# ScalarE instead of SyncE issues the weight loads of a graph-attention kernel's outer projections

## The edit

The loads of the next blocks in rounds 0 to 3 move from SyncE to ScalarE. ScalarE issues the first three after it has seen the bias ready; after it has taken unit `u` out of PSUM it issues the load behind block `u + 3`, and in every third unit those behind `u + 2` and `u + 3`. It waits for `w_lo` of the block first, and does not wait for `mm_done`. SyncE issues only the transposes in these rounds, and no longer waits for the splits of blocks that TensorE transposes. From round 4 on the order is as before.

```diff
+        outer = [(w, i) for w in (wq, wk, wv) for i in range(2)]
+        inner_w = [(w, i) for i in range(2) for w, _ in inner]
...
             def turn(it, k):
                 u = 6 * it + k
-                sp.wait_ge(w_lo, u + 1)
                 if on_pe(it, k, it < 4):
                     return
+                sp.wait_ge(w_lo, u + 1)
                 sp.wait_ge(mm_done, u - 2)
...
             for it in range(8):
                 for k in range(6):
                     turn(it, k)
-                    if it < 3:
-                        load(k, outer[k], 2 * it + 2)
-                    elif it < 7:
+                    if it < 4:
+                        continue
+                    if it < 7:
                         load(k, inner_w[k], 2 * it - 6)
...
+            def next_load(it, k):
+
+                w, i = outer[k] if it < 3 else inner_w[k]
+                act.wait_ge(w_lo, 6 * it + k + 1)
+                act.dma_start(raw[k][:], rows(w)[i + (2 * it + 2 if it < 3 else 0)]).then_inc(raw_in[k], 16)
+
             act.wait_ge(bias_ready, 1)
+            for k in range(3):
+                next_load(0, k)
             def outer_round(it):
                 for k in range(6):
                     w_ahead(it, k, True)
...
                     act.activation(ybuf[k % 2][:], acc_bank[k % 2][:, 0:N], ACT.Identity, bias=b, scale=W_BACK
                                    ).then_inc(y_ready, 1)
+                    if k % 3 == 0 and 6 * it + k:
+                        next_load(it, k + 2)
+                    if k % 3 != 2 and 6 * it + k + 3 < 24:
+                        next_load(it if k < 3 else it + 1, (k + 3) % 6)
```

More of the change, by code:

```diff
@@ L443, in _ @@
                 sp.dma_start(x[:, t, :], x_d[P * t:P * (t + 1), :]).then_inc(x_in[t], 16)
-            outer = [(w, i) for w in (wq, wk, wv) for i in range(2)]
-            inner_w = [(w, i) for i in range(2) for w, _ in inner]
             for k, (w, i) in enumerate(outer):
```

## What the kernel has to compute

```python
xn = layernorm(x)
q = xn @ wq.T + bq            # outer projections: three weights of 1024 x 1024
k = xn @ wk.T + bk
v = xn @ wv.T + bv
q2 = (q @ wiq.T + biq)...     # inner projections, then 16 heads of attention with an edge mask
k2 = (k @ wik.T + bik)...
v2 = (v @ wiv.T + biv)...
x = x + attention(q2, k2, v2, mask) @ wo.T + bo
x = x + routed_ffn(layernorm(x))      # 4 of 8 experts can be chosen, top 2
```

## Where the time went without the edit

| what | value |
|---|---|
| median of three runs | 511.22 us (509.47 to 512.78) |
| profiled execution: its own time, its span | 512.55 us, 510.8 us |
| TensorE matmul busy, share of the span | 484.8 us, 95% |
| VectorE, ScalarE busy | 363.7 us (71%), 274.8 us (54%) |
| granted TensorE clock, mean | 0.995 |
| matmuls of the outer stage and of two inner projections (line 772, xt_hi operand) | 98.2 us, 317 ns each, 4.2 us idle before them |
| weight loads, 512 KB each | wq 5.2, wk 4.2, wv 4.8 us from issue to landing (medians) |
| DMA transposes, first 215 us | 30, 5.0 us from issue to landing (median) |
| DMA queue of SyncE, first 215 us | 41.61 MB, 79.9% of the 16 DMA engines |
| DMA queue of ScalarE, first 215 us | 0.69 MB, 1.1% |

### Its profile

How to read it: one execution, slowest core, us unless ns; L and a number is a source line. 1 busy time by engine, 2 the same in 40 slices (tenths; PEclk the granted TensorE clock), 3 DMA queues, 4 the chain that set the end, 5 groups by cost and what they waited for, 6 DMA issues and landing times.

```text
span 510.8 us, 12147 instructions
## 1 busy us (share of the span) xinstructions
PE 484.8 (95%) x4680; PEld 373.6 (73%) x4680; DVE 363.7 (71%) x813; ACT 274.8 (54%) x484; POOL 108.2 (21%) x142
## 2 busy tenths in 40 slices
PE   7998999999999999999997999978999999999997
PEld 7765566665767776776777998746888887788783
DVE  6599686435477777777777648889766775767787
ACT  3653344444687777777777403433655554655451
POOL 6026777720101010010033000231020000300200
PEclk9999899999999999999999999999999999999999
DMA  7779888997999787776787972478889877997943
GB/s 285 267 171 201 213 171 205 217 247 192 256 260 227 175 189 176 180 197 161 183 215 151 187 155 82 115 223 246 243 223 275 254 210 252 305 284 213 281 142 124
DMA packets 160952, 106.64 MB, mean 209 GB/s; under 512 B 104644, under 2 KB 145892, under 8 KB 160904
## 3 DMA queue, kind: packets, MB, share of 16 engines
q1 hardware_dynamic: 154400, 91.76, 71.2%
q0 software_dynamic: 5024, 10.78, 6.7%
q10 hardware_dynamic: 1480, 3.44, 2.0%
HBM read 74.22 MB, written 7.10 MB: 159 GB/s over the span
## 4 chain that ended last, share of the span: by engine, by line
PE 56%; DVE 21%; issue 9%; ACT 7%; DMA 5%; SPq 1%; ACTq 0%; DVEq 0%; POOL 0%
PE bank L772 20%; PE bank L1144 13%; PE bank L1158 7%; PE bank L971 6%; DMA w<-xn 4%; DVE xn L1598 2%; DVE w L1825 2%; PE bank L896 2%; ACT xn L1265 2%; DVE pt L1578 1%; PE bank L914 1%; PE bank L746 1%; ACT y L1352 1%; PE bank L1206 1%; PE bank L802 1%
## 5 line engine op out<-in xcount | busy, mean ns | idle before, releaser
L772 PE MATMUL bank<-xt_hi,w 128*128 128x384 f16 (+1 forms) x416 | 98.2, 317 | 4.2 <-DMA w<-xn 4.2
L1144 PE MATMUL bank<-xn,w 128*128 128x224 f16 x800 | 95.2, 259 | 2.6 <-DVE kt_hi L2065 1.4
L1144 PEld LDWEIGHTS bank<-xn,w 128*128 128x128 f16 x800 | 76.7, 98 | 4.8 <-DVE w L1825 2.2
L1825 DVE SCALAR_TENSOR_TENSOR w<-raw,w 128x1024 f16<-128x1024 f32 x45 | 54.8, 1222 | 17.0 <-ACT w L1409 16.9
L772 PE MATMUL bank<-xt_lo,w 128*128 128x384 f16 (+1 forms) x208 | 64.7, 317 | 0.0
L1409 ACT ACTIVATE w<-raw 128x1024 f16<-128x1024 f32 x45 | 47.1, 1053 | 32.3 <-PE bank L1144 30.4
L1598 DVE SCALAR_TENSOR_TENSOR xn<-raw,xn 128x1024 f16<-128x1024 f32 x44 | 53.8, 1223 | 10.4 <-ACT xn L1265 9.9
L772 PEld LDWEIGHTS bank<-xt_hi,w 128*128 128x128 f16 x416 | 40.1, 99 | 28.3 <-DMA w<-xn 4.8
L674 POOL DMA_INDIRECT edge_mask<-val,place x48 | 50.4, 1050 | 21.0 <-issue 12.5
L1265 ACT ACTIVATE xn<-raw 128x1024 f16<-128x1024 f32 x44 | 46.5, 1056 | 2.5 <-DMA w<-xn 2.1
L1329 ACT ACTIVATE probs<-masked,negmax 128x384 f32<-128x384 f32 x48 | 29.5, 615 | 22.2 <-DVE negmax L1729 20.7
(11 more groups left out here) (269 smaller groups left out, 988.5 us busy)
## 6 DMA issues: line engine op xcount, KB each, us to landing
raw<-in_L_ffn_w SPq DMA_DIRECT2D x62, 512.0 KB, 5.2
raw<-in_L_gnn_wq SPq DMA_DIRECT2D x8, 512.0 KB, 5.2
raw<-in_L_gnn_wk SPq DMA_DIRECT2D x8, 512.0 KB, 4.2
raw<-in_L_gnn_wv SPq DMA_DIRECT2D x8, 512.0 KB, 4.8
raw<-in_L_gnn_wiq SPq DMA_DIRECT2D x8, 512.0 KB, 4.5
raw<-in_L_gnn_wik SPq DMA_DIRECT2D x8, 512.0 KB, 4.4
raw<-in_L_gnn_wiv SPq DMA_DIRECT2D x8, 512.0 KB, 3.8
raw<-in_L_gnn_wo SPq DMA_DIRECT2D x8, 512.0 KB, 4.2
```

The lines of the kernel that those rows point to most:

```text
L772: mm = pe.matmul(acc, w[wi][:, k, :], act[ai][:, k, :], start=(k == 0 and wi == 0 and ai == 0), stop=(k == KD - 1 and wi == 1))
L1144: mm = pe.matmul(bank[which][:, 0:CAP], w[wi][:, k, :], xe[ai][:, k, :], start=(k == 0 and wi == 0 and ai == 0), stop=(k == KD - 1 and wi ...
L1825: dve.scalar_tensor_tensor(out=wb[b][1][:].rearrange("p k c -> p (k c)"), in0=raw[slot][:], scalar=W_SCALE, in1=wb[b][0][:].rearrange("p k ...
```

## A guess before measuring

The prediction took TensorE to bound the outer stage: 511.2 us, less 1.5 us of waits won back, plus 0.5 us for a stall in round 0, gave about 510.2 us, range 504.5 to 517 us.

## Measured

Run time went up by 4.2%.

The changed kernel took 534.85 us (median of four runs, 528.95 to 540.91) against 510.95 us of the kernel before in the same comparison: a ratio of 1.042, 95% interval 1.036 to 1.048, so some 4% slower. The profiled execution took 533.59 us with a span of 531.8 us, 21.0 us longer than the span before.

The account below looks back on a forecast made before the run.

Parts of the forecast that it names:

- TensorE bounds the stage: Outer stage: TensorE is the limit, busy for all 24.00 us between 64 and 88 us.
- its 4.2 us of waiting: First 215 us: TensorE's whole wait for transposed weights, the most that SyncE's order can cost.
- the transpose's 2.8 us of slack: Outer stage: 7.8 us from issue to need less a 5.0 us landing; a load beside it eats most.
- 1 to 2 us come back: Outer stage: the longest wait, from 44 to 64 us, shrinks but stays; 1 to 2 of 4.2 us are won.
- the 7.8 us from issue to need: Outer stage: a transpose goes out when a unit ends and is needed two products later, 2 x 3.90 us.
- The median landing of 5.0 us: Time a transpose was taken to need to land, leaving 2.8 us of the 7.8 us.
- the three waits that I counted: First 215 us: TensorE's waits for transposed weights, 4.2 us together, the longest 2.9 us.
- ScalarE's issue of loads hides: Rounds 0 to 3: ScalarE pays some 0.58 us a load, hidden within a period of 3.90 us.
- its new waits for VectorE cost 0.5 us in round 0: ScalarE's waits for VectorE's split bite only in round 0, off the path; 0.5 us added for a stall.
- The 2.3 us a period: ScalarE's work for two activations, a split and a load, set against 3.90 us.
- The way to the other side: Outer stage: earlier paired loads, or held issue, cost half a microsecond on some 16 units, about 519 us; slower 0.17.

Follow-up runs that it names:

- the run made of them: Changed kernel with loads on SyncE's queue, one a unit, a unit later, SyncE also waiting for unit 23 before the inner stage's first transpose: 518.06 us, ratio 1.0129.

## Afterwards

### Why the prediction was wrong

**The main cause.** The outer stage lost its time to transposes that ran beside bulk loads of another queue: TensorE waited 17.1 us for transposed weights instead of 4.2. With both on SyncE's queue a transpose and a load go mostly one after the other. With the loads on ScalarE's, two loads of 512 KB go out at the moment of a transpose in six of twelve cases, as at 86.58 us, the first 30 ns before it and the second 0.3 us behind it: they take the DMA engines first, and what is left of them runs interleaved with the transpose. From issue to its first packet a transpose of the outer stage took 2.0 us on average before, and 4.0 us after the change. The packets of these first 12 transposes (those of 256 bytes, 2048 to a transpose) give, from first to last packet, beside what bulk traffic the other queues moved meanwhile:

```
transpose          1    2    3    4    5    6    7    8    9   10   11   12   mean
before, us       3.6  3.0  4.6  2.4  2.7  3.7  2.5  3.0  2.3  3.3  2.5  4.2   3.1
  other queues KB  0    0    0    0    0    0    0    0    0    0    0  432     36
changed, us      4.9  4.7  3.6  2.7  1.9  5.9  3.1  8.4  4.5  4.9  3.3  9.6   4.8
  other queues KB 244 632  384  100    0  140  412  608  376  616  456  656    385
```

Those beside more than 600 KB took 4.7 to 9.6 us; in the kernel before, where only the last had company, the mean was 3.1 us. (A transpose that takes longer also sees more bytes go by, so the table alone does not say which makes which.) From issue to landing, by the semaphore events of the trace, the twelve took 4.8 to 10.5 us before, 5.7 in the median, and 6.3 to 13.6 after the change, 9.7 in the median (where an event is missing in the trace, at least so much). The six that held up the chain to the end took 8.9 to 13.6 us. Both sides lose: between 91 and 98 us of the changed kernel (busy tenths and GB/s in 40 slices, the two queues' shares, and the load's landing)

```profile
DMA  3777799994397699989999999989999999999999
GB/s 29 54 54 78 37 79 70 221 92 61 101 126 154 208 271 265 224 244 208 161 147 160 180 66 64 63 44 48 28 40 189 70 66 69 70 72 37 64 258 343
...
q1 hardware_dynamic: 1158, 0.29, 74.2%
q10 hardware_dynamic: 151, 0.55, 39.2%
...
raw<-in_L_gnn_wv ACTq DMA_DIRECT2D x1, 512.0 KB, 10.9
```

the engines are busy and move often under 80 GB/s; the load beside the transpose needs 10.9 us, where wv loads had a median of 4.8 before. SyncE feels it too: issuing a transpose held it 3.4 us in the median before and at most 5.2, after the change 4.7 and at most 10.3.

**What shows it.** With the loads left on ScalarE, at the same points and with the same waits, and cut to an eighth of their bytes, TensorE waited 2.5 us instead of 17.1 and the inner stage began 3.0 us earlier than before. So it is the bytes of the loads in flight, not their issue or ScalarE's waits. With the 24 loads at the same places of the program but on SyncE's queue the kernel took 515.14 us, a ratio of 1.008 to before instead of 1.042; there they also went out 3.7 us later (medians), behind the transposes. With one load a unit, two thirds of them a unit later, still from ScalarE, the ratio was 1.0125, and nine of twelve transposes moved their data in 2.3 to 2.8 us. So a second queue alone is not enough for the loss; it takes several loads in flight beside a transpose. Whether pairs sent from ScalarE a unit later would also have been harmless no run shows.

**The account.** Up to the point where the inner k product is taken out of PSUM (135.66 us before, 153.62 after), TensorE does the same 884 matmuls (stretch, length, TensorE busy, and so on to granted clock, share of busy DMA engines and GB/s; first before, then after):

```profile
0.00:135.66 135.66, 127.95 (x884) 86.55 (x885) 88.00 (x229) 63.21 (x106) 64.36 (x88) 0.99 0.87 218
0.00:153.62 153.62, 131.72 (x884) 86.38 (x885) 88.50 (x229) 63.58 (x105) 63.91 (x88) 0.96 0.84 191
```

Of the 17.96 us, 14.2 are idle time (21.9 against 7.7 us) and 3.8 are busy time. Of the idle time 12.9 us are the waits for transposes, and 1.0 us a wait for VectorE at the start, before any moved load. The busy time grew as the granted clock stood at its lower level (1.2 instead of 2.4 GHz) for 13.6 us instead of 3.4, in stretches that began within three of the four waits of over 3 us, down to a mean of 0.80 between 88 and 104 us.

The longest wait, 5.2 us up to 36.69 us, is for the first transpose, and it comes from the loads that ScalarE sends at the start. SyncE had sent these three at 13.85, 18.45 and 22.63 us, well apart. ScalarE sends them only once it has seen the bias ready:

```profile
22.79 0.84 ACTq L1305 DMA_DIRECT2D raw<-in_L_gnn_wq  x2
23.67 0.44 ACTq L1305 DMA_DIRECT2D raw<-in_L_gnn_wk  x1
```

They, and two more at 26.58 and 28.97, meet the transpose issued at 26.58, which landed after 10.06 us (5.3 before). With the loads cut to an eighth, at the same points, it landed after 5.4 us and the wait was 0.5 us. So the change did not only send loads earlier: it sent the first two later, in a bunch.

The other 3.0 us of span lie behind the k product (378.2 us to the end against 375.1), and are not the loads': with small loads, and with one queue, that part also took 378.2 us. 1.2 us of them are a longer wait for a transfer of k (1.4 instead of 0.2 us). The other 1.8 us lie in one later stretch of 405 matmuls (before, then after):

```profile
331.03:383.91 52.88, 48.35 (x405) 38.03 (x403) 42.81 (x86) 24.02 (x36) 8.85 (x8) 1.00 0.80 230
350.29:404.96 54.67, 49.73 (x405) 38.92 (x404) 43.35 (x86) 24.13 (x36) 8.86 (x8) 0.97 0.79 224
```

There the granted clock stood at the lower level from 364.0 to 367.4 us after the change, and not before. Why it fell there is not shown.

**Point by point.**

- *TensorE bounds the stage, so at most its 4.2 us of waiting can be won.* Right: with the loads made nearly free the stage won 3.0 us.
- *A load beside a transpose eats most of the transpose's 2.8 us of slack but not more, so 1 to 2 us come back.* This is the step that failed. I charged the load its own length. But with six of the twelve transposes two loads went out at once, and side by side neither kept its pace: eleven of the twelve transposes landed later than the 7.8 us from issue to need, and TensorE waited 17.1 us. The slack was too large from the start as well. The median landing of 5.0 us, from which I took it, is that of only 6 of the 30 transposes, all issued from 127.84 us on; for the others the page has no landing. The twelve of the outer stage took 5.7 us in the median, and two of them already more than 7.8. The trace of before had a transpose with company, at 105.30 us beside GpSimd's two copies of 576 KB, and it landed after 10.54 us; it is one of the three waits that I counted and did not look into.
- *ScalarE's issue of loads hides, and its new waits for VectorE cost 0.5 us in round 0.* It held: ScalarE's issues took 0.33 to 0.45 us each, its longest new idle time behind VectorE was 0.86 us, and with small loads the same issues and waits cost nothing. Two details were off. The 2.3 us a period for two activations, a split and a load are 2.8 us by the rows (0.58 + 0.57 + 1.06 + 0.58), still under 3.90. And ScalarE does not send a load only after the second activation, but about 1 us earlier, together with the transpose.
- *The way to the other side: loads sent earlier and two at a time slow each transpose past its slack, half a microsecond on 16 units, 519 us, at 17%.* The mechanism was the right one, its size not: there are 12 such units, not 16, the six on the chain to the end landed 1 to 6 us after the 7.8 us, and the lost clock came on top.

The Trainium skill, "DMA: Bandwidth & Descriptors", section "Issuing engines are not separate DMA queues", says that DMAs of different engines end up on the same 16 DMA engines and interleave, and that issuing from several engines saves only the time on the sequencer. The trace agrees that the two interleave; that this is not free when one of the two is a transpose is what the stretch from 88 to 104 us shows, 161 GB/s at a share of busy DMA engines of 1.08. The Trainium skill, "Advanced Engine Details and Errata", section "X-Bar Transpose (TRN2)", says that transposing DMAs are as fast as regular ones. That nearly agrees for the outer stage's transposes before the change (5.7 us from issue to landing in the median, loads of the same 512 KB 4.2 to 5.2), and does not for the six on the chain after it (8.9 to 13.6 us).

**What stays open.** How the DMA engines come to move so little when a transpose and loads share them: the packets show the stall, not its reason. How much of the loss is the second queue's and how much that of sending the loads at the moment of the transpose was not separated: that would take ScalarE's pairs sent a unit later, or single loads on one queue without the added wait that spoiled the run made of them. The 0.8% that remained with one queue were not tracked down over several executions; in the profiled one (517.3 us), of 4.8 us of span 3.1 lie behind the k product and 1.5 before the first product.

### What to carry to other kernels

A load moved to another engine's queue is not only issued at another time, it gives up its place in line: ask which transfers the line kept apart. Do not let two or more bulk loads go out on another queue together with a DMA transpose on the critical path; spread them singly, or order them behind it on its queue. Take the landing times for such an estimate from the stage itself, and see how many transfers a median covers. Before pricing such an overlap, look in the trace for a place where it already happens, as here the one 10.5 us transpose beside GpSimd's copies.

### What the runs showed of the hardware

- A DMA transpose of 512 KB ran 2.3 to 4.6 us from first to last packet when alone or behind loads of its own queue, and up to 9.6 us beside 656 KB of another queue; the load suffers as well, 10.9 us instead of some 5. With single loads on the other queue nine of twelve took 2.3 to 2.8 us.
- The share of busy DMA engines does not tell throughput: 1.08 at 161 GB/s after the change, 0.94 at 217 GB/s in the same 16 us before.
- SyncE is held while it issues a transpose, 3.4 us in the median, and up to 10.3 us when the DMA engines are shared, so an issue can itself be a place where congestion shows.
